# The next group's normalisation moved to the middle of a tick, weight pieces moved to the end of a step, and one-hot work split over steps

**Trace summary.** How to read it: one execution, slowest core, us unless ns; L and a number is a source line. 1 busy time by engine, 2 the same in 40 slices (tenths; PEclk the granted TensorE clock), 3 DMA queues, 4 the chain that set the end, 5 groups by cost and what they waited for, 6 DMA issues and landing times.

```text
span 1441.6 us, 25319 instructions
## 1 busy us (share of the span) xinstructions
PE 1184.6 (82%) x9412; PEld 1003.5 (70%) x9413; DVE 709.3 (49%) x1194; ACT 635.6 (44%) x1140; POOL 355.5 (25%) x284
## 2 busy tenths in 40 slices
PE   3484667596986969796889887899999999998786
PEld 1263656475774857785778775789999898986565
DVE  3565645456563646554358944433333333332454
ACT  3463434455553545533365444554444444442231
POOL 0404242433133233422100021121121122103453
PEclk9797968799896979997999998999999999999788
DMA  3111020200101010101234233211111111213444
GB/s 112 30 44 59 1 66 1 66 1 23 51 23 51 8 52 1 47 20 51 67 110 143 93 98 116 95 49 50 49 46 49 51 44 51 51 45 107 136 133 124
DMA packets 60959, 86.97 MB, mean 60 GB/s; under 512 B 7184, under 2 KB 50832, under 8 KB 60752
## 3 DMA queue, kind: packets, MB, share of 16 engines
q1 hardware_dynamic: 54064, 67.24, 14.5%
q0 software_dynamic: 6816, 18.62, 4.7%
HBM read 59.88 MB, written 25.95 MB: 60 GB/s over the span
## 4 chain that ended last, share of the span: by engine, by line
PE 63%; issue 12%; DVE 9%; POOL 9%; ACT 5%; DMA 2%; SPq 0%; POOLq 0%; DVEq 0%; ACTq 0%
PE ps L1277 25%; PE ps L1286 21%; PE ps L1137 4%; POOL W L779 4%; POOL W L785 2%; PE ps L1127 2%; PE ps L1199 2%; PE ps L1111 2%; PE ps L1206 1%; PE ps L1257 1%; POOL W L803 1%; DMA wstage<-in_w_ffn 1%; PE ps L1343 1%; DVE W L1433 1%; ACT W L1013 1%
## 5 line engine op out<-in xcount | busy, mean ns | idle before, releaser
L1277 PE MATMUL ps<-late_room,W 128*128 128x256 f16 x3408 | 435.6, 289 | 56.3 <-DVE late_room L1757 28.9
L1277 PEld LDWEIGHTS ps<-late_room,W 128*128 (+1 forms) x3408 | 349.9, 104 | 129.7 <-issue 51.6
L1286 PE MATMUL ps<-W,late_room 128*128 (+1 forms) x3408 | 387.8, 273 | 6.0 <-issue 5.1
L1286 PEld LDWEIGHTS ps<-W,late_room 128*128 128x128 f16 x3408 | 334.1, 98 | 47.7 <-issue 5.5
L1022 ACT ACTIVATE ps<-ps 128x512 f32<-128x512 f32 x284 | 165.4, 583 | 450.9 <-PE ps L1277 418.8
L1614 DVE SCALAR_TENSOR_TENSOR late_room<-ps,late_room 128x512 f16<-128x512 f32 x284 | 189.9, 688 | 282.3 <-ACT late_room L1027 274.2
L1027 ACT ACTIVATE late_room<-ps 128x512 f16<-128x512 f32 x284 | 162.6, 596 | 2.5
L1111 PE MATMUL ps<-idt,W 128*128 128x128 f32 x256 | 43.9, 324 | 124.9 <-issue 56.5
L1111 PEld LDWEIGHTS ps<-idt,W 128*128 128x128 f32 x256 | 33.9, 165 | 132.5 <-issue 78.5
L1433 DVE SCALAR_TENSOR_TENSOR W<-W 128x512 f32<-128x512 f32 x144 | 111.8, 778 | 23.8 <-ACT W L895 20.4
L1137 PE MATMUL ps<-W 128*128 128x512 f16 x384 | 96.5, 395 | 1.5 <-DVE W L1608 1.5
(11 more groups left out here) (161 smaller groups left out, 1275.3 us busy)
## 6 DMA issues: line engine op xcount, KB each, us to landing
wstage<-in_w_ffn SPq DMA_DIRECT2D x40, 512.0 KB, 3.7
ys_d<-late_room SPq DMA_DIRECT2D x39, 256.0 KB
late_room<-in_x SPq DMA_DIRECT2D x8, 512.0 KB, 4.6
W<-in_x SPq DMA_DIRECT2D x8, 512.0 KB, 4.2
x2n_d<-W SPq DMA_DIRECT2D x8, 512.0 KB, 2.9
base_d<-W SPq DMA_DIRECT2D x8, 512.0 KB, 4.2
late_room<-base_d SPq DMA_DIRECT2D x16, 256.0 KB
acc_d<-late_room SPq DMA_DIRECT2D x12, 256.0 KB
```

The costliest lines, as they stand in the source:

```text
L1277: last = pe.matmul(up_bank(n, c)[:, f * XT:(f + 1) * XT], weight(slot, d, hw, cols), x_halves[:, hx, d], start=(q == 0), stop=(q == len(pa ...
L1286: last = pe.matmul(down_bank(b)[:, c * D:(c + 1) * D], hs[b][:, hh, f, c * P:(c + 1) * P], weight(slot, DB + f // 4, hw, cols), start=(q = ...
```

**Starting point.**

| stretch (us from the start) | PE busy | DVE busy | ACT busy | POOL busy | PE clock |
|---|---|---|---|---|---|
| whole span, 1441.6 | 1184.6 | 709.3 | 635.6 | 355.5 | 0.903 |
| 100 to 150, early ticks | 23.32 | 32.91 | 21.63 | 20.14 | 0.76 |
| 300 to 350, middle of a full tick | 46.81 | 35.60 | 28.71 | 15.55 | 1.00 |
| 350 to 400, turn of a tick | 38.15 | 24.95 | 23.72 | 14.82 | 0.80 |
| 360 to 366, in that turn | 4.11 | 1.52 | 1.57 | 0.00 | 0.50 |
| 850 to 900, routed tiles with pieces | 35.74 | 21.58 | 22.99 | 5.67 | 0.90 |
| 900 to 1300, routed tiles without | 394.59 | 148.66 | 181.23 | 68.35 | 0.99 |

**Task.**

```python
x = x + _L0_attn_ref(_layernorm(x), Wq, Wk, Wv, Wb, conv_q, conv_k, conv_v, g, Wo)
x = x + _L0_ffn_ref(_layernorm(x), centroids, routing_bias, Wfc_r, Wproj_r, Wfc_sh, Wproj_sh)

# attention, chunks of C = 64 tokens:
q = silu(causal_dwconv(x @ Wq)); k and v likewise; q, k divided by their norms; beta = sigmoid(x @ Wb)
A = einsum('bnihd,bnjhd->bnij', K * beta, K)
T = inverse of (I + strictly lower part of A), row by row
W = T @ (K * beta); U = T @ (V * beta)
scan over the chunks: u = U - W * diag(S); o = q * diag(S) + tril(q.k) * u; S = S + K^T u
out = rmsnorm(o) * g @ Wo

# feed-forward: 2 shared experts for every token, 8 routed ones of which each token takes 2
routing_scores = sigmoid(raw); _, top_idx = top_k(sigmoid(raw + routing_bias), 2)
top_w = softmax(routing_scores at top_idx)
return x + sum of shared gelu(x Wfc) Wproj + sum of top_w * gelu(x Wfc_r[e]) Wproj_r[e]
```

**Patch.** In a tick, the ahead stage (group t) moves: VectorE's statistics from slot 10 to slot 3, GpSimd's power from slot 11 (behind the masks of slot 9) to slot 4, VectorE's product from 11 to 6, ScalarE's normalisation from 12 to 9, TensorE's transposes with their two evictions from 13 to 10. GpSimd's power over the edges goes from slot 11 to 13, its use on VectorE from 12 to 14. The transposed group (`xnT`) shares bank 7 with the tail's fills; its waits are moved to match.

In the late units the pieces are split at the end of a step, behind the down product's eviction, instead of between the unit's own eviction and the next tile's; two a step instead of three. In the router, the comparison by column now comes at part 4, the comparisons by lane at parts 5 and 6 instead of all at part 4, and the multiplication by the tile's first token is done by GpSimd instead of VectorE.

```diff
--- before.py
+++ after.py
@@ -75,7 +75,7 @@
 TABLE_STEP = 7
 LANE_TILES = 8
 LANES_HOT = TOPK * TTOK // LANE_TILES
-LOADS = [2] * 9 + [0] * (N_SH * EARLY - 9) + [3, 3, 3, 3, 2]
+LOADS = [2] * 9 + [1] + [2] * 6 + [1]
 TABLE_ROOM = (RT_PIECES - 13) * PIECE
 TABLE_PIECE = RT_PIECES - 13
 assert sum(LOADS) == RT_PIECES
@@ -215,7 +215,7 @@
     return Tile(G_FINAL + v, REST_ROWS[EARLY + v])
 
 
-def late_units(eng, turn, up, down, between=None):
+def late_units(eng, turn, up, down, between=None, spare=None):
 
 
 
@@ -230,11 +230,15 @@
         if k + 2 < len(units) and units[k + 2][1] == 0:
             turn(units[k + 2][0])
         down(*units[k])
+        if spare and k + 1 < len(LOADS):
+            spare(k + 1)
         if between:
             between(k)
 
     turn(units[0][0])
     up(*units[0])
+    if spare:
+        spare(0)
     for k in range(base + PEELED):
         step(k)
     pairs = (R_TILES - 2 - PEELED) // 2
@@ -277,15 +281,6 @@
                 extra(slot, t)
 
 SPLIT_AT = [(8, 1), (9, 1), (13, 1), (14, 1), (8, 2), (9, 2), (13, 2), (14, 2)]
-TOPS_STEP = len(LOADS)
-
-
-def step_of(t, e):
-
-    if not isinstance(t.g, int) or t.g >= G_FINAL:
-        return None
-    k = t.unit(e) - U_EARLY
-    return k if k <= TOPS_STEP else None
 
 
 
@@ -523,6 +518,7 @@
         routed = sem("routed")
         lanes_hot = sem("lanes_hot")
         cols_hot = sem("cols_hot")
+        cols_tagged = sem("cols_tagged")
         table_done = sem("table_done")
         idx_ready = sem("idx_ready")
         x_gathered = [sem(f"x_gathered{b}") for b in range(2)]
@@ -778,7 +774,7 @@
                     for s in range(1, LEVELS):
                         pool.tensor_tensor(CT[:, s - 1], AT, masks[:, s].unsqueeze(1).to_broadcast([P, GT, P]),
                                            ALU.mult).then_inc(masked, 1)
-                if slot == 11:
+                if slot == 13:
 
                     pool.wait_ge(*fr.empty(n, "edges"))
                     kept_edges = esq[:, 0:DB * GCH * (b + 1)]
@@ -811,7 +807,7 @@
                     pool.tensor_tensor(xr, xr, x2n, ALU.add).then_inc(base_ready, 1)
 
             def ahead(slot, n, b):
-                if slot == 11:
+                if slot == 4:
 
                     pool.wait_ge(stats, 3 * n + 3)
                     pool.tensor_tensor(rstd, rstd, minus_half[:, 0:GT], ALU.pow).then_inc(rstd_ready, 1)
@@ -838,6 +834,12 @@
                 for c in range(XB):
                     gather(t, c, gath[:, j, c:c + 1])
 
+            for c in range(TOPK):
+                half = scr["colh"][:, 0, TTOK * c:TTOK * (c + 1)]
+                if not c:
+                    pool.wait_ge(cols_tagged, 1)
+                pool.tensor_tensor(half, half, scr["tilec"].unsqueeze(2).to_broadcast([P, TTOK, IDX_COLS]),
+                                   ALU.mult).then_inc(cols_hot, 1)
             pool.wait_ge(idx_ready, 1)
             for i in range(PEELED):
                 gather_static(i)
@@ -1003,7 +1005,7 @@
                     act.activation(xs[n % 2][:, 0], x2nT[:, :, 0:XT], ACT.Copy, scale=X_SCALE).then_inc(fed_high, 1)
 
             def ahead(slot, n, b):
-                if slot == 12:
+                if slot == 9:
                     act.wait_ge(nmr_ready, n + 1)
                     if n:
 
@@ -1012,7 +1014,7 @@
                     for k in range(GT):
                         act.activation(xn[:, k], xl[:, k], ACT.Identity, bias=nmr[:, k:k + 1],
                                        scale=rstd[:, k:k + 1]).then_inc(xn_ready, 1)
-                if slot == 13:
+                if slot == 10:
                     for d in range(DB):
                         act.wait_ge(*ah.full(n, f"xnT{d}"))
                         act.activation(xnT[:, 0, d], ah.bank(f"xnT{d}"), ACT.Copy, scale=X_SCALE).then_inc(xnT_high, 1)
@@ -1067,16 +1069,16 @@
 
             def unit_of(t, e):
                 unit(t.unit(e), t.unit_par(e))
-                k = step_of(t, e)
-                if k is not None:
-                    for p in range(sum(LOADS[:k]), sum(LOADS[:k + 1])):
-                        act.wait_ge(rw_in[p % 2], 16 * (p // 2 + 1))
-                        if p == TABLE_PIECE:
-
-                            act.wait_ge(table_done, 1)
-                        act.activation(piece(SH_PIECES + p, 0), wstage[:, p % 2:p % 2 + 1, :], ACT.Copy,
-                                       scale=W_SCALE).then_inc(rw_high, 1)
-                if k == TOPS_STEP:
+
+            def split(k):
+                for p in range(sum(LOADS[:k]), sum(LOADS[:k + 1])):
+                    act.wait_ge(rw_in[p % 2], 16 * (p // 2 + 1))
+                    if p == TABLE_PIECE:
+
+                        act.wait_ge(table_done, 1)
+                    act.activation(piece(SH_PIECES + p, 0), wstage[:, p % 2:p % 2 + 1, :], ACT.Copy,
+                                   scale=W_SCALE).then_inc(rw_high, 1)
+                if k == len(LOADS) - 1:
 
                     act.wait_ge(picked, 1)
                     for c in range(TOPK):
@@ -1085,7 +1087,7 @@
             def nothing(*_):
                 pass
 
-            late_units(act, x_high_half, unit_of, nothing)
+            late_units(act, x_high_half, unit_of, nothing, spare=split)
 
 
         @block.tensor
@@ -1210,9 +1212,9 @@
 
                     pe.wait_ge(tt_ready, n + 1)
                     for d in range(DB):
-                        if d == 1:
-
-                            pe.wait_ge(*ah.empty(min(n + 2, GROUPS - 1), "xnT1"))
+                        if d == 1 and not n:
+
+                            pe.wait_ge(*ah.empty(2, "xnT1"))
                         by_tile(tl, n, f"ZK{d}", lambda to, k: pe.matmul(
                             to, Kt[b][:, k, d * P:(d + 1) * P], X[b][:, k], start=True, stop=True))
                 if slot == 1:
@@ -1246,6 +1248,9 @@
 
                     pe.wait_ge(x2n_ready, GT * (n + 1))
                     for d in range(DB):
+                        if d == 1:
+
+                            pe.wait_ge(*ah.empty(min(n + 3, GROUPS - 1), "xnT1"))
                         turn_back(tl, n, f"x2nT{d}", x2n, d)
                 if slot == 14:
 
@@ -1259,12 +1264,12 @@
                     last.then_inc(tl.sem_full, 1)
 
             def ahead(slot, n, b):
-                if slot == 13:
+                if slot == 10:
 
                     pe.wait_ge(xn_ready, GT * (n + 1))
                     if n >= 3:
 
-                        pe.wait_ge(*tl.empty(n - 3, f"x2nT{DB - 1}"))
+                        pe.wait_ge(*tl.empty(n - 3, "attn1"))
                     for d in range(DB):
                         turn_back(ah, n, f"xnT{d}", xn, d)
 
@@ -1466,7 +1471,7 @@
                                       masks[:, 0].unsqueeze(1).to_broadcast([P, GT, P]), ALU.mult).then_inc(fr.empty(n, "AT")[0], 1)
                     dve.wait_ge(*fr.empty(n, "AT"))
                     dve.tensor_tensor(XTr, XTr, idt[:].unsqueeze(1).to_broadcast([P, GT, P]), ALU.add).then_inc(x0t_ready, 1)
-                if slot == 12:
+                if slot == 14:
                     dve.wait_ge(enorm, n + 1)
                     rn = esq[:, 0:DB * GCH * (b + 1)].rearrange("p (c t) -> p c t", t=b + 1)
                     dve.tensor_tensor(edge(QT[b], b), edge(QT[b], b), rn, ALU.mult).then_inc(q_edges, 1)
@@ -1595,13 +1600,13 @@
                                                  ALU.mult, ALU.subtract).then_inc(fed_low, 1)
 
             def ahead(slot, n, b):
-                if slot == 10:
+                if slot == 3:
                     dve.wait_ge(xl_in[b], 16 * (n // BATCH + 1))
                     layer_stats(n, xl, bn, mv, rstd, stats)
-                if slot == 11:
+                if slot == 6:
                     dve.wait_ge(rstd_ready, n + 1)
                     dve.scalar_tensor_tensor(nmr, mv[:, :, 0], -1.0, rstd, ALU.mult, ALU.mult).then_inc(nmr_ready, 1)
-                if slot == 13:
+                if slot == 10:
 
                     for d in range(DB):
                         dve.wait_ge(xnT_high, DB * n + d + 1)
@@ -1713,26 +1718,22 @@
                     then(dve.tensor_copy(r["lanef"], lane[:]))
                     then(dve.tensor_scalar(col[:], pos_i[:], 7, None, ALU.logical_shift_right))
                     then(dve.tensor_copy(r["colf"], col[:]))
+                hot, tagged = r["colh"][:, 0], r["colh"][:, 1]
                 if part == 4:
-
-                    for c in range(TOPK):
-                        for q in range(TTOK // LANE_TILES):
-                            tiles = slice(LANE_TILES * q, LANE_TILES * (q + 1))
-                            dve.tensor_tensor(r["laneh"][:, TTOK * c + LANE_TILES * q:TTOK * c + LANE_TILES * (q + 1)],
-                                              r["lanec"].unsqueeze(1).to_broadcast([P, LANE_TILES, P]),
-                                              r["lanef"][:, c, tiles].unsqueeze(2).to_broadcast([P, LANE_TILES, P]),
```

(32 more changed lines are left out.)

**Effect.** The edit saved 7.3% of the run time.

| | median of runs (us) | range | ratio to before, 95% interval |
|---|---|---|---|
| before | 1448.18 | 1440.61 to 1448.90 (10 runs) | |
| changed | 1342.61 | 1331.02 to 1348.72 (10 runs) | 0.9272 (0.9242 to 0.9302) |

A forecast was written before the change was run, and what follows sets the result against it. TensorE was taken to bound both places, the turn of a tick and the late steps. 1448 less 92 us and 34 us gave 1322, rounded to 1325 us, 8 in 10 between 1288 and 1370 us.

The forecast's parts named there:

- the attention: Ticks: normalisation chain moved ahead of the masks gives 92 us: 58 us, three times some 10 us, and 4 us.
- behind the idle time the clock is at half: Turn of a tick: clock 0.50 from 360 to 366 us; its TensorE work is about 7 us at full clock.
- The full ticks: Four attention ticks: each of 82.0 us loses 14.5 us at its turn, 58 us in all.
- the transposes' handovers in the middle: Middle of a tick: TensorE must now wait in order for the moved transposes, charged at 3 us.
- its strongest way to the other side: Slot 10: single-bank transposes and ScalarE's 2.1 us delay the second normalisation, last pieces stall tiles: 1455 us; slower 0.03.
- The early ticks: Three emptier attention ticks, bound by waits: some 10 us gained in each.
- The tick behind the full ones: The attention tick that follows the four full ticks: 4 us gained.
- The late steps: Late units: two pieces a step, staged already, instead of three, and lane comparisons off the evictions: 34 us gained.
- the routed steps with three pieces: Four late steps of 18.5 us, where the third piece waits for its load: 7 us back in each.
- the last piece: Late steps: it now lands just before its tile, a loss of 3 us.
- The first step: First of the late steps: 7 us more gained.
- the smaller router parts: Late steps: 3 us gained where the lane comparisons held up the evictions.

**Why the prediction was right.**

The forecast was 1325 us, 1288 to 1370 us, and 1342.61 us was measured. The direction and the cause held. The forecast put 92 us on the attention and 34 us on the late units, together 126 us (its late terms, 28, 7 and 3 less 3, add up to 35). The whole gain was 105.6 us; with the attention's part alone it was 83.3 us, with the late units' part alone 23.1 us. Nearly every term was forecast too large, so the errors add up and do not cancel; the sum stayed in the range all the same.

**The main cause.** The turn of a tick is taken here as the stretch from GpSimd's power for the second normalisation to the next tick's first inverse product. In it TensorE waited for the next group's normalisation, whose small power stood in GpSimd's queue behind the masks (6.3 us) and the edges' power (2.9 or 5.4 us). Moving only the statistics, that power and the edges' power, with ScalarE's and TensorE's part left in place, took the kernel from 1447.2 to 1378.6 us: 68.6 of the 105.6 us of the whole change, and of the 83.3 us of its attention part (1363.9 us alone). So the place in GpSimd's queue was most of the price, with what it did to the clock. From the timeline before:

```profile
...
344.03 6.29 POOL L779 TENSOR_TENSOR W<-W 128x512 f32<-128x512 f32 x5
...
347.21 0.70 DVE L1410 TENSOR_SCALAR W<-W 128x4 f32<-128x4 f32 x1
...
350.28 2.89 POOL L785 TENSOR_TENSOR W<-W 128x16 f32<-128x16 f32 x1
353.14 1.00 POOL L817 TENSOR_TENSOR W<-W 128x4 f32<-128x4 f32 x1
...
```

VectorE's statistics were ready at 347.91 us and the small power (L817) started at 353.14 us, behind the masks (L779) and the edges' power (L785): VectorE's own place was not what held it up. The other 14.7 us of the attention's part came with ScalarE's and TensorE's work moved too.

**The wait cost twice.** The prediction said that behind the idle time the clock is at half (0.50, which is 1.2 GHz), and it counted that work at full clock in its new turn. This was right, and it was a large part of the price. With 40 unread matmuls in the wait and nothing moved, the turn fell from 31.9 to 25.8 us and the kernel from 1449.7 to 1419.3 us. About 6 us of that turn were clock, beside 10.4 us of waiting. The clock also explains the run in which the edges' power alone was moved: 2.9 us less waiting in a turn, but 4.1 us less time for the same 101 matmuls too, and 58.3 us over the whole kernel where I expected 25 to 33 us. The Trainium skill, "TensorE: Matmul & The Clock Gate", Part 1, says that the gate is set by how busy TensorE has been and has two rates, 1.2 and 2.4 GHz; the filler run agrees, with a granted clock of 1.00 in place of 0.68 over the same turn.

**The full ticks.** Forecast 14.5 us each for four; the traces show 13.6, 13.1, 13.9 and 13.2 us, 53.8 us in place of 58. The middle of a tick is untouched, 50.16 us in both (292.89 to 343.05, and 258.78 to 308.94). I charged 3 us for the transposes' handovers in the middle. They cost 4.9 us: ScalarE begins the second normalisation 7.3 us after the power it needs, not 2.4 us, as its own 2.1 us for the next group, the single bank's second handover and an up product that waits behind both stand in front. That up product ran at half clock (0.50 from 313 to 316 us) and took 2.65 us where it took 1.47 us, so about 1.2 of the 4.9 us are clock again. The prediction had this delay as its strongest way to the other side, at 1455 us; it came, but only at this size. In the turn of 18.8 us TensorE is idle for 4.4 us, and it was 14.0 of 31.9 us.

**The early ticks.** Forecast 10 us each for three, 30 us; they gave 5.7, 3.6 and 11.25 us, 20.5 us. This is the term that was most over-sized. In the one that gave 3.6 us (from 71.9 to 68.4 us between two groups' masks) 10.0 us had come by GpSimd's first product of the scan, 15.8 us behind the start of the masks and 25.8 us before. Then 6.4 us were lost again: TensorE stood idle for 8.4 us (6.3 us before) and ran at 0.50 from 133 to 147 us, and its next products, up to the second inverse product behind the wait, took 7.5 us longer than the same ones before (two sets of 16 small ones 3.41 us each, and 2.23 and 1.84 us before). Why the clock stayed low for so long is not shown. The prediction rested on rows of a full tick and took these ones by guess. The tick behind the full ones, forecast 4 us, gave 5.5 us, and from the last tick to the first late up product 1.4 us were lost.

**The late steps.** Forecast 34 us, measured 23.7 us in the trace up to the up product of routed tile 8 and 23.1 us with that part alone (1424.1 us). Two of the four terms held in the main: the routed steps with three pieces gave 27.5 us (forecast 28), as the five steps in which their waits and slow clock fall went from 82.1 us to 54.6 us, and the last piece cost 4.7 us (forecast 3), 3.0 us of wait and 1.7 us of slow clock. The other two failed. The first step gave 1.9 us, not 7: TensorE had other products to do while VectorE waited for the load of the third piece, so of the chain's load of 4.67 us only a gap of 1.7 us was left on TensorE. And the smaller router parts gave -1.0 us, not 3. The multiplication that went to GpSimd took 9.6 us there and slowed VectorE's two weight pieces from 2.35 to 7.88 us; TensorE's gap in front of the next up product was 6.6 us, with 5.7 us in front of the same one before the change. With the multiplication back on VectorE the gap is 1.0 us and that stretch 6 us shorter, and the whole kernel takes 1339.2 us, not to be told from 1342.6 us. The Trainium skill, "GPSIMD Engine Reference", Key points, says that GpSimd shares its SBUF interfaces with VectorE and contends with instructions that have two SBUF inputs. The trace agrees: the pieces have two and were slowed, and four evictions with one input in PSUM took 2.48 us beside the same multiplication and without it.

**The rest.** The last stretch, which the change does not touch, was 1.9 us longer. Why is not shown.

**What stays open.** The gains of the partial changes overlap, through the clock, and can't be summed: 58 us for the edges' power and 69 us with the statistics' power moved too. In a full tick the second gave only 0.5 us more than the first (74.6 against 75.1 us), though the masks are 6.3 us. How much the statistics' power gives alone, with the edges' power left in front, was not tried. Nor was the changed kernel with a second bank for the transposes, so the 4.9 us of delay is read from the trace only.

**What to carry to other kernels.**

Where a short operation of a chain that ends a stage sits in the queue of a slow engine behind long ones that nobody needs yet, issue it before them: a 1 us power behind 9 to 12 us of masks and of another power cost this kernel 69 us over its ticks, clock included. Count such a wait of TensorE together with the clock of the work behind it, here 10 us and 6 us; moving the edges' power alone shortened the wait by less than a third and gave back two thirds of the second part. Before work goes from VectorE to GpSimd, look at what VectorE does at that moment: beside its instructions with two SBUF inputs the move can cost as much as it frees.

**What was not expected of the hardware.**

A turn with 11.2 us of idle time had its clock back sooner (0.79 over the turn, 13.8 us for 101 matmuls) than one with 6.9 us (0.72, 17.5 us for the same 101). The first is the one with the edges' power alone moved, the second the one with the statistics' power moved too. Their short pauses are the same (1.00, 1.17 and 1.41 us); only the wait in front of the first transposes differs, 7.58 and 3.32 us. In windows of 1 us, the clock of the first fell to 0.50 between 331 and 332 us, within the wait, and came back between 341 and 342 us, about 6 us after TensorE had gone on (335.89 us). That of the second fell between 317 and 318 us, just as TensorE went on (317.08 us), and came back between 330 and 331 us, so nearly all of its work in the turn ran at half clock. The length of the wait alone does not tell what it costs. In the changed kernel the clock fell too (0.50 from 313 to 316 us), though no pause there was longer than 2.42 us. The runs do not show the rule behind it.

The same attention code took 4.9 us longer in one execution than in another (the last tick's power at 628.63 and at 623.70 us), in three steps of 1.6 to 1.7 us, the first of them before 170 us. Differences under 5 us between such kernels have to be read stretch by stretch.
